# Four-layer graph network on one core: the second layer's edge-feature product in four row groups of TensorE

### What is the reference?

```python
def _L1_gnn_ref(h, edge_index, edge_features, n, W1, b1, W2, b2):
    rows, cols = (edge_index[0], edge_index[1])
    msg_input = jnp.concatenate([h[rows], h[cols], edge_features], axis=-1)
    hidden = jax.nn.gelu(msg_input @ W1 + b1, approximate=False)
    messages = hidden @ W2 + b2
    return jax.ops.segment_sum(messages, rows, num_segments=n)
...
h = jnp.maximum(_layernorm(x, axis=-1), 0.0)
x = x + _L1_gnn_ref(h, edge_index, edge_attr_32, 12500, L1_gnn_W1, L1_gnn_b1, L1_gnn_W2, L1_gnn_b2)
```

### What does the change do?

The edge-feature product of a group becomes four matmuls of 32 rows: matmul j takes rows 32j to 32j+31 of the same tile of features and of a weight tile that now holds the 32 x 128 weights once in each 32-row strip, and writes 128 columns. Each of the four edges of a place now has a PSUM bank of its own, so a group fills the first 128 columns of four banks, and there are two such sets where there were four banks. The one-hot products are the same four matmuls, each into its own bank. The copy to SBUF is split: VectorE copies the first two banks, ScalarE the other two, and TensorE and GpSimd wait for both. The blanking of the block-diagonal weights by GpSimd goes.

```diff
--- before.py
+++ after.py
@@ -1435,16 +1435,14 @@
 
     W, N = m.windows, m.groups
     with ExitStack() as ctx:
-        def bank(name, dt=F32):
-            return ctx.enter_context(nc.psum_tensor(name, [P, BANK], dt))
-
         GP = G * P
         index = ctx.enter_context(nc.sbuf_tensor("c_index", [P, SLOTS, 1], I32))
-        ef_t, w1_ef, places, oh_t, out = parts_of(m.acc, DEEP * P, K * F, DEEP * GP // 2, SLOTS * GP, SLOTS * GP)
+        ef_t, w1_ef, places, oh_t, out = parts_of(m.acc, DEEP * P, F, DEEP * GP // 2, SLOTS * GP, SLOTS * GP)
         ef_t = ef_t.rearrange("p (s e) -> p s e", s=DEEP)
         places = places.bitcast(BF16).rearrange("p (s e) -> p s e", s=DEEP)
         oh_t, out = (a.rearrange("p (s e) -> p s e", e=GP) for a in (oh_t, out))
-        sum_ps = [bank(f"c_sum_ps{b}") for b in range(SLOTS)]
+        sum_ps = [ctx.enter_context(nc.psum_tensor(f"c_sum_ps{b}", [P, G * BANK], F32))[:, :]
+                  .rearrange("p (g n) -> p g n", g=G)[:, :, 0:F] for b in range(2)]
         row_in, sent = m.row_in, m.moved
         row_in.use(DEEP, 1)
         sent.use(SLOTS, 1)
@@ -1452,8 +1450,8 @@
         placed.use(DEEP, 1)
         onehot = Steps(nc, ctx, "c_onehot_made", before=7)
         summed = Steps(nc, ctx, "c_summed", before=7)
-        made = Steps(nc, ctx, "c_made", before=3)
-        weights_blank, weights_in = (ctx.enter_context(nc.semaphore(n)) for n in ("c_weights_blank", "c_weights_in"))
+        made, made_too = Steps(nc, ctx, "c_made", before=1), Steps(nc, ctx, "c_made_too", before=1)
+        weights_in = ctx.enter_context(nc.semaphore("c_weights_in"))
         block = ctx.enter_context(nc.Block())
 
         @block.sync
@@ -1470,10 +1468,8 @@
                     sp.dma_start(places[:, k:k + SLOTS, :].rearrange("p s e -> p (s e)"), quad_of(m.dloc_rows, q, SLOTS)
                                  ).then_inc(placed.sems[k], 16)
 
-            sp.wait_ge(weights_blank, 1)
             for j in range(K):
-                sp.dma_start(w1_ef[j * NEF:(j + 1) * NEF, j * F:(j + 1) * F], w1[2 * F:2 * F + NEF, :]
-                             ).then_inc(weights_in, 16)
+                sp.dma_start(w1_ef[j * NEF:(j + 1) * NEF, :], w1[2 * F:2 * F + NEF, :]).then_inc(weights_in, 16)
             in_step(sp, N, DEEP, (SLOTS, load_places), (0, load))
 
         @block.vector
@@ -1492,7 +1488,8 @@
                 v.wait_ge(sent.sems[s], sent.before(q, s))
                 v.tensor_scalar(index[:, s, :], m.chunk_b[:, bass.ds(q, 1)], 0.0, None, ALU.add)
                 v.wait_ge(summed.sem, summed.after(q))
-                v.tensor_copy(out[:, s, :], sum_ps[s][:, :]).then_inc(made.sem, 1)
+                v.tensor_copy(out[:, s, 0:2 * F].rearrange("p (g f) -> p g f", g=2), sum_ps[k % 2][:, 0:2, :]
+                              ).then_inc(made.sem, 1)
 
             made.start(v)
             onehot.start(v)
@@ -1503,30 +1500,46 @@
             def sums(q, k):
                 window = window_register(nc, pe, m.window_a, q, W)
 
-                pe.wait_ge(made.sem, made.before_reuse(q, SLOTS))
+                pe.wait_ge(made.sem, made.before_reuse(q, 2))
+                pe.wait_ge(made_too.sem, made_too.before_reuse(q, 2))
                 pe.wait_ge(row_in.sems[k], row_in.after(q, k))
                 pe.wait_ge(onehot.sem, onehot.after(q))
-                pe.matmul(sum_ps[k % SLOTS][:, :], ef_t[:, k, :], w1_ef, start=True, stop=False)
                 for j in range(G):
-                    last = pe.matmul(sum_ps[k % SLOTS][:, j * F:(j + 1) * F], oh_t[:, k % SLOTS, j * P:(j + 1) * P],
+                    of = slice(j * NEF, (j + 1) * NEF)
+                    pe.matmul(sum_ps[k % 2][:, j, :], ef_t[of, k, :], w1_ef[of, :], start=True, stop=False)
+                for j in range(G):
+                    last = pe.matmul(sum_ps[k % 2][:, j, :], oh_t[:, k % SLOTS, j * P:(j + 1) * P],
                                      m.table[:, bass.ds(window, 1), :].rearrange("p w f -> p (w f)"),
-                                     start=False, stop=j == G - 1)
+                                     start=False, stop=True)
                 last.then_inc(summed.sem, 1)
 
             pe.wait_ge(weights_in, 16 * K)
             summed.start(pe)
             in_step(pe, N, DEEP, (1, sums))
 
+        @block.scalar
+        def _(act):
+            def take(q, k):
+                s = k % SLOTS
+
+                act.wait_ge(sent.sems[s], sent.before(q, s))
+                act.wait_ge(summed.sem, summed.after(q))
+                act.activation(out[:, s, 2 * F:4 * F].rearrange("p (g f) -> p g f", g=2), sum_ps[k % 2][:, 2:4, :], ACT.Copy
+                               ).then_inc(made_too.sem, 1)
+
+            made_too.start(act)
+            in_step(act, N, DEEP, (0, take))
+
         @block.gpsimd
         def _(pool):
             def send(q, k):
 
+                pool.wait_ge(made_too.sem, made_too.after(q))
                 wait_apart(m, pool, made.sem, made.after(q))
                 pool.indirect_dma_start(
                     m.by_b1, bass.IndirectOffsetOnAxis(ap=index[:, k, :], axis=0), out[:, k, :], None
                 ).then_inc(sent.sems[k], 16)
 
-            pool.memset(w1_ef, 0.0).then_inc(weights_blank, 1)
             in_step(pool, N, SLOTS, (0, send))
             for k in range(SLOTS):
                 pool.wait_ge(sent.sems[k], sent.after(N - SLOTS + k, k))
```

### What did one profiled run look like?

How to read it: one execution, slowest core, us unless ns; L and a number is a source line. 1 busy time by engine, 2 the same in 40 slices (tenths; PEclk the granted TensorE clock), 3 DMA queues, 4 the chain that set the end, 5 groups by cost and what they waited for, 6 DMA issues and landing times. The chain is left out here.

```text
span 10649.1 us, 299623 instructions
## 1 busy us (share of the span) xinstructions
PE 9343.3 (88%) x71454; PEld 8303.9 (78%) x71455; DVE 7809.2 (73%) x21606; ACT 4566.5 (43%) x12216; POOL 4777.3 (45%) x5663
## 2 busy tenths in 40 slices
PE   5677777775999999999899999999788887889998
PEld 3566666664899999989767769999677776788997
DVE  8866666665888888889966668999666555656885
ACT  0133333332888888820400006666333554323454
POOL 0277777776577777720045550000000775002774
PEclk9988888887999999999999999999799999999998
DMA  8155555554355555579467778776599777576446
GB/s 352 59 195 195 195 194 194 195 194 170 117 156 156 156 156 155 156 223 280 123 229 261 259 252 224 220 220 189 178 321 318 211 206 164 167 233 197 123 122 97
DMA packets 1458630, 2080.28 MB, mean 195 GB/s; under 512 B 174891, under 2 KB 986515, under 8 KB 1453459
## 3 DMA queue, kind: packets, MB, share of 16 engines
q1 hardware_dynamic: 1241746, 1494.95, 44.1%
q0 software_dynamic: 216832, 584.75, 18.7%
HBM read 1039.66 MB, written 1039.36 MB: 195 GB/s over the span
## 5 line engine op out<-in xcount | busy, mean ns | idle before, releaser
L728 POOL DMA_INDIRECT edges_by_dst<-segment_sums,o_index x1664 | 1667.7, 1002 | 913.4 <-issue 487.1
L1841 POOL DMA_INDIRECT node_table<-h_by_src,d_index x568 | 548.4, 966 | 2074.1 <-DVE d_index L1852 1893.7
L680 PE MATMUL o_look_ps<-node_table,o_onehot_t 98*128 98x196 f32 x3328 | 948.1, 415 | 449.7 <-DVE segment_sums L588 418.3
L1895 ACT ACTIVATE d_onehot<-d_onehot_bf 128x512 f32<-128x512 bf16 x1136 | 765.6, 674 | 810.7 <-DVE d_onehot_bf L1858 596.6
L680 PEld LDWEIGHTS o_look_ps<-node_table,o_onehot_t 98*128 98x128 f32 x3328 | 581.1, 218 | 622.0 <-DVE segment_sums L588 431.2
L1841 POOL DMA_INDIRECT node_table<-g_by_src,d_index x568 | 546.3, 962 | 940.2 <-DVE d_index L1852 732.8
L1282 POOL COPY a_stack<-a_rows_in 128x128 f32<-128x128 f32 x1704 | 860.3, 536 | 7.6 <-DMA a_rows_in<-edges_by_dst 4.8
L1511 PEld LDWEIGHTS c_sum_ps<-node_table,segment_sums 128*128 128x128 f32 x4544 | 598.1, 192 | 272.6 <-issue 272.6
L1729 DVE COPY f_out<-f_own_ps 128x256 f32<-128x256 f32 (+1 forms) x1136 | 402.8, 355 | 553.8 <-DMA h_by_src<-f_out 226.8
L1760 ACT ACTIVATE f_out<-f_own_ps 128x256 f32<-128x256 f32 (+1 forms) x1136 | 375.9, 331 | 972.2 <-DMA h_by_src<-f_out 409.5
L701 ACT ACTIVATE o_onehot_t<-o_onehot_t_ps 98x512 f32<-98x512 bf16 x416 | 248.4, 597 | 1239.9 <-PE o_onehot_t_ps L639 1225.2
(11 more groups left out here) (213 smaller groups left out, 25105.6 us busy)
## 6 DMA issues: line engine op xcount, KB each, us to landing
b_rows_in<-messages_by_src SPq DMA_DIRECT2D x568, 258.0 KB
messages_by_src<-node_table SPq DMA_DIRECT2D x416, 352.0 KB
e_hidden<-hidden_by_src SPq DMA_DIRECT2D x568, 256.0 KB
f_places<-sloc_rows SPq DMA_DIRECT2D x284, 512.0 KB, 5.1
h_by_src<-f_out SPq DMA_DIRECT2D x568, 256.0 KB
hidden_by_src<-node_table SPq DMA_DIRECT2D x416, 349.5 KB
a_rows_in<-edges_by_dst SPq DMA_DIRECT2D x568, 146.0 KB
edges_by_dst<-node_table SPq DMA_DIRECT2D x40, 2048.0 KB, 50.2
```

The costliest lines, as they stand in the source:

```text
L680: pe.matmul(look_ps[k % 2][:, at:at + 2 * W], oh_t[:, k % SLOTS, j * P:(j + 1) * P], m.before_unit[:, k % 2, j, :, :].rearrange("d c s -> ...
L728: pool.indirect_dma_start(m.by_a, bass.IndirectOffsetOnAxis(ap=index[:, k, j:j + 1], axis=0), rows[:, k, j, :], None).then_inc(sent.sems[k ...
L1841: pool.indirect_dma_start(other[:, k, :, :].rearrange("p g c -> p (g c)"), None, source, bass.IndirectOffsetOnAxis(ap=index[:, k, :], axis ...
L1895: act.activation(oh[:, k % 2, :, :], oh_bf[:, k % 2, :, :].rearrange("p n g -> p g n"), ACT.Copy).then_inc(widened.sem, 1)
```

### What were the times without the change?

| | before |
|---|---|
| time, median of 3 runs | 10627.42 us (10626.85 to 10633.23) |
| profiled execution | 10650.84 us, span 10649.1 us |
| `layer1_terms`: first and last one-hot matmul | 5369.3 and 6371.3 us |
| PE busy, whole span | 9343.3 us (88%) |
| PEld busy | 8303.9 us (78%) |
| DVE busy | 7809.2 us (73%) |
| ACT busy | 4566.5 us (43%) |
| POOL busy | 4777.3 us (45%) |
| mean granted TensorE clock | 0.945 of full speed |
| DMA | 2080.28 MB, mean 195 GB/s |

### What was predicted before the run?

TensorE was taken to bound the stage at 1.75 us a group; with TensorE at 1.44 us and DMA at 1.52 us, the likeliest group was 1.50 us. So 0.25 x 568 = 142 us off, about 10490 us, range 10435 to 10640.

### Faster or slower?

About level: a run takes 0.35% less time than it did.

| | before | after |
|---|---|---|
| time, median of 6 runs each | 10630.02 us | 10592.33 us |
| span of the profiled execution | 10649.1 us | 10597.6 us |
| terms stage, first to last one-hot matmul | 1002.0 us | 969.9 us |
| one group of it, on average over 568 | 1.764 us | 1.708 us |

The ratio of after to before is 0.9965, with a 95% interval of 0.9955 to 0.9975. The change takes off 37.7 us where 142 us were forecast. The stage itself gives 32.1 us in the profile. The profiled spans differ by more, 51.5 us, and a part of that is no work of the change: the first projection of the program, long before the changed stage, starts at 2655.0 us after and at 2665.6 us before.

A forecast was written before the change was run, and what follows sets the result against it.

The forecast's parts named there:

- TensorE bounds the stage before: In the changed stage of 568 groups, TensorE's ten passes were taken to set the 1.75 us of each group.
- Passes in different row groups overlap: In the edge-feature product, 32-row passes in different row groups were taken, as likelier than not, to run concurrently, 0.55 us, not 0.88.
- the five pass lengths: Time forecast for the four edge-feature products if row groups overlap but each product's two passes stay in order: 0.55 us.
- the weight loads may queue: Strongest way to the other side: 16 weight loads on TensorE queue at 0.11 us each, 1.76 us; slower given 0.12.
- TensorE's group of 1.44 us: TensorE's time for one group after the change if row groups overlap, against 1.75 us before.
- The other limits, at their average: Per group of the stage: GpSimd sends every 1.27 us, ScalarE's copy about 0.38 us, DMA's limit 1.38/0.91 = 1.52 us.
- Two-deep PSUM as the danger: In the slower case, two-deep PSUM adds waits of 0.1 us and the stage grows some 60 us, to 10690 us.

### Why the forecast had the right sign and was four times too large

The main cause of the measured outcome: TensorE's work on one group of edges fell from 1.75 to 1.52 us, which over 568 groups would be 131 us, but the stage came down only from 1.764 to 1.708 us a group, 32 us, because about every fourth group waited for its edge features to land. Two things made transfers late: the four output slots were too few for the scatters' return, and the feature loads were issued behind the broadcast of places. With eight output slots and the feature loads issued four groups earlier, the same TensorE work and the same bytes ran at 1.530 us a group, and the kernel took 10517.37 us, 139 us less than the 10656.09 us of the kernel before. So about 100 us of gain were lost to slots and issue order, not to a limit of an engine.

The step that failed is the fourth below. The measured time lies within the wide range given (10435 to 10640 us), but the change is 37.7 us where 142 us were forecast.

- **TensorE bounds the stage before.** Right. It was busy for 797.18 of 800 us, and eight output slots in the kernel before changed its time by a ratio of 0.9997 (0.9987 to 1.0007). (The stage's 1005 us over 568 groups are 1.77 us; the 1.75 us are TensorE's own.)
- **Passes in different row groups overlap.** Right. The eight 32-row passes take 0.44 us from start to start of the next block, not 0.89 us as eight full-row passes do, nor the 0.55 us of the five pass lengths that were counted. The forecast said that the weight loads may queue; they don't. Eight loads of the changed kernel, of 184 ns each, lie within 0.31 us, and the eight of the one-hot block within 0.97 us:

```profile
5700.38 0.31 PEld L1509 LDWEIGHTS c_sum_ps<-segment_sums 32*128 32x128 f32 x8
...
5700.81 0.97 PEld L1511 LDWEIGHTS c_sum_ps<-node_table,segment_sums 128*128 128x128 f32 x8
```

  With all 128 rows in each of the four products, and all else as in the changed kernel, the kernel took 10675.86 us beside 10657.37 us of the kernel before, and sixteen passes 1.78 us. The Trainium skill ("TensorE: Matmul & The Clock Gate", Part 3) says that matmuls in different row groups run concurrently. By that rule, the trace agrees.
- **TensorE's group of 1.44 us.** Slightly off: it is 1.52 us. The one-hot block, forecast unchanged at 0.89 us, now takes 1.08 us (5700.82 to 5701.90). These 0.19 us are more than the 0.11 us by which the overlap beat the 0.55 us counted, so the edge-feature product costs 0.63 us net, against 0.86 us before and 0.55 us forecast.
- **The other limits, at their average.** This is the step that failed. The forecast took the DMA engines' busy time per group, 1.38 us, over a share of 0.91 that a later stage reached, and made 1.52 us of it (its 1.50 us a group even lies below that limit). The kernel as changed reached only a share of 0.81 to 0.82, and 1.708 us a group. With more slots and earlier feature loads the share of 0.91 was reached, at 1.530 us, so 0.91 was no bad figure for throughput; whether the DMA engines could do more is not shown, as TensorE's 1.52 us bound there. What the sum left out is the round trip of an output slot. In one turn of the changed kernel ScalarE filled a slot at 5704.68, GpSimd had issued its scatter by 5707.04, and the slot was free again at 5711.35: 6.67 us in all. Four slots at 1.52 us a group allow 6.08 us, at 1.75 us 7.0 us. So the same four slots were enough before and too few after. In turn the late slot held up VectorE's one-hots, for which SyncE waits before it issues the places and, behind them, the features.
- **Two-deep PSUM as the danger.** Not borne out: with the places loaded only once, PSUM still two deep, the group took 1.529 us. In the changed kernel TensorE waited 9.4 us in 800 us for a copied set. With early feature loads and still four output slots it waited 67.1 us, as the copies stood waiting for scatters; whether four sets would have covered that was not run.
- **The sign on the trace beforehand.** In the same 800 us of the kernel before, VectorE already waited 95.0 us for scatters, in single waits of up to 2.8 us, and the forecast has no term for it. It was harmless only while TensorE was slower.

Why the transfers land late is shown as far as this: with eight slots alone the kernel gained some 35 us more than the change, by the ratios (0.9932 beside 0.9965), with earlier feature loads alone nothing (0.9967), with both about 100 us (0.9872). Leaving out the places' broadcast has nearly the same effect (10513.83 us beside 10657.37 us), but it also frees the feature loads from their place behind it, so it does not single out the burst. The Trainium skill ("DMA: Bandwidth & Descriptors", Queues, rings and completion order) says that a DMA engine with work on several queue rows takes their packets in turn. No run here shows that order. The trace shows the DMA engines at a share of 1.05 while the copies wait. Whether splitting the burst of 512 KB into smaller loads would do as well as more slots was not tried.

### What carries over to other kernels?

When the bounding engine is made faster, work out for each ring of buffers whether its slots times the new period still cover the time from filling a slot to having it back, at its worst and not its average (here 6.08 us against 6.67 us). A small wait for landings beside a busy engine is the early sign. If one kind of buffer is deepened and only a part of the gain comes, look for the next cause in the waits: here more slots alone left 1.64 us, earlier loads alone 1.71 us, and both together 1.53 us. A DMA share well below what another stage reaches (here 0.81 beside 0.91) is a reason to look at buffers and issue order before bandwidth. Windows that swing between full and empty are a weaker hint: here the kernel before had some too.

### What did the runs show of the hardware?

- Passes of f32 matmuls with 32 rows in four row groups overlapped, weight loads included: eight passes took 0.44 us from the start of their block to that of the next, where eight passes with all 128 rows took 0.89 us.
- The block of eight full-row passes that follows such a block took 1.08 us, against 0.89 us where it follows full-row passes (in the kernel with all 128 rows, 5703.17 to 5704.06). So changing between row groups and the full array cost about 0.2 us a group here. The weight loads show where it sits: with all 128 rows throughout, a block's loads start 0.11 us ahead of its first pass (5703.06 and 5703.17), while in the changed kernel no load runs between the end of the 32-row loads (5700.69) and 5700.81, and the first full-row load, of 0.19 us, starts only with its block (5700.82). Why the load isn't started earlier was not isolated.
